# A macaron transformer block on eight cores: order of the first loads, and the products that fill TensorE's opening

## The chip, the cores and the metric

The kernel runs on one Trainium2 chip, on all 8 of its cores, each with its own share of the tokens. The metric is the device time in microseconds of the slowest core. The engines go by their names in the profile: PE is TensorE (PEld its weight loads), DVE VectorE, ACT ScalarE, POOL GpSimd, SP SyncE, whose queue issues most of the transfers.

## The reference

The input is x of 2 rows x 1024 tokens x 256 features, float32. Three blocks follow each other, each with a residual:

```python
x = x + 0.5 * ffn(layernorm(x))
x = x + attn(layernorm(x))
x = x + 0.5 * ffn(layernorm(x))

def ffn(x):                                  # 256 -> 1024 -> 256
    x = fwht(x * SU_ug) / SCALE              # normalised Walsh-Hadamard transform
    x_up = x @ W_up.T * (Wscale_ug[:INTER] * SCALE)
    x_gate = x @ W_gate.T * (Wscale_ug[INTER:] * SCALE)
    x = jax.nn.silu(x_gate) * x_up
    x = fwht(x * SU_dp) / SCALE
    return x @ W_down.T * (Wscale_dp * SCALE)
```

The attention has 16 heads of 128, causal, with ALiBi slopes as bias. Both feed-forward blocks use the same weights.

## The kernel before

Four cores share one of the two rows. Each core computes the first feed-forward block and the keys for all 1024 tokens of its row, in two groups of 512, and then attention and the second feed-forward block for its own 256 tokens. Most matrix products are made of three products of a high and a low part (`mm3`, lines 69 to 71), so that weights and activations are split first: ScalarE writes the high part, VectorE the low part.

The order of the work is written out by hand: `schedule()` lists steps, and every engine walks the same list `SCHEDULE` and does its own part of each step, with semaphores between them. An engine does its instructions strictly in this order, so one that waits holds up all that it has behind it.

The opening, up to the first gate/up product, is this:

- SyncE issues its first 15 loads before it walks the list: `xs` in two parts of two token tiles each (line 1036; 256 KB each, semaphores `x_in[0]` and `x_in[1]`), three of the eight blocks of the gate and up weights `raw_ug` (line 1033, `load_ug`, 256 KB each), the down weights `raw_dn` in one piece of 1 MB (line 1039), the other five blocks of `raw_ug`, the scales `ws_rows`, the second half of `xs` and the causal bias. ScalarE issues the load of `small` (line 1440, 141 KB: the identity, the Hadamard matrix, signs and scales).
- VectorE writes zeros to `own_x`, a buffer that is not used until much later, and TensorE multiplies them: `warm_up`, four products of 128x128 by 128x512 in float32 into `bank[0]` (line 1352). In the trace each product is two records.
- `ln1_stats` (VectorE, line 497) takes the statistics of the first two tiles, GpSimd raises the variance to the power -0.5 (line 511), `ln1_apply` (VectorE, line 541) normalises into `y`. `ln1_turn` transposes `y` on TensorE with the identity from `small` (line 554, four products) and splits it with the signs (ScalarE line 563, VectorE line 574). VectorE takes the statistics of the next two tiles ahead of its part of that split.
- `had1` multiplies by the Hadamard matrix (TensorE line 617, eight products of 256 columns) and splits the result into `ffn_y_t` (ScalarE line 625, VectorE line 631).
- `ug_hi` and `ug_lo` split a block of `raw_ug` (ScalarE line 1446, VectorE line 1740). `up_gate` 0 to 7 multiplies `ffn_y_t` with the eight blocks. The first two blocks are done for the first half of the tokens and then for the second.
- `dn_sum` begins the Hadamard transform of the down weights on VectorE (line 1621). Its first two pieces stand ahead of VectorE's part of the second `had1`.

Of the kernel before, what the change touches and what calls it, by code (L numbers as in the profile page):

```python
# [29 lines left out]
P = 128  # L30
# [28 lines left out]
LEAD = 4  # L59
RAW = 3  # L60
PROBS = 3
WARM_UP = 4
LAG = 3
ALONE = 4

# [31 lines left out]
def schedule():  # L97

    out = []
    add = lambda *step: out.append(step)  # L100
# [23 lines left out]
    add("ln1_apply", 0)  # L124
    add("ln1_stats", 1)
    add("ln1_turn", 0)
    add("ug_hi", 0)
    add("ln1_apply", 1)
    add("ug_lo", 0)
# [263 lines left out]


SCHEDULE = schedule()


# [33 lines left out]
def item_no(*item):  # L431
    return ITEMS.index(item)
# [341 lines left out]
def build(nc, x, ug, dn, ws_dp, wq, wk, wv, wo, c_small, c_bias, out):  # L774
    spill = nc.dram_tensor("w_dn_spill", [P, 2 * JC * D], F32).ap()
    whole = ExitStack()
    with whole:
# [3 lines left out]
        bank = [b[:, :] for b in psum]  # L781


        small = sb("small", [P, 2 * P + NV])
# [16 lines left out]
        own_x = sb("own_x", [P, QT, D])  # L801
# [42 lines left out]
        with ExitStack() as first:  # L844
            fb = lambda n, shape, dt=F32: first.enter_context(nc.sbuf_tensor(n, shape, dt))
            xs, y1 = fb("xs", [P, KT, D]), fb("y1", [P, TT, D])
# [13 lines left out]
        small_in, dn_in = sem("small_in"), sem("dn_in")  # L860
        ug_in = [sem(f"ug_in{n}") for n in range(JC)]
        x_in, bias_in = [sem(f"x_in{n}") for n in range(4)], sem("bias_in")
# [36 lines left out]
        def fold_bank(n):  # L899
            return bank[6 + n % 2]  # L900
# [36 lines left out]
        def raw_split(kind, pair):  # L937
            return raw_qk[:, "qk".index(kind) * RAW_PAIRS + pair, :]
# [77 lines left out]
        def last_score(quad):  # L1016
            return through(PIECES, lambda e: e[0] // KT == quad)
# [3 lines left out]
        @block.sync  # L1021
        def _(sp):
            w_views = {"q": wq, "k": wk, "v": wv, "o": wo}

            def load_weight(n):
                if n >= RAW:
                    sp.wait_ge(w_lo, n - RAW + 1)
                kind, pair = WEIGHTS[n]
                sp.dma_start(w_raw[:, n % RAW, :], w_views[kind][pair])\
                    .then_inc(w_in[n % RAW], 16)  # L1030

            def load_ug(j):
                sp.dma_start(raw_ug[:, j, :], ug[j]).then_inc(ug_in[j], 16)

            for n in range(2):
                sp.dma_start(xs[:, 2 * n:2 * n + 2, :], x[n]).then_inc(x_in[n], 16)
            for n in range(3):
                load_ug(n)
            sp.dma_start(raw_dn[:, :, :], dn).then_inc(dn_in, 16)
            for j in range(3, JC):  # L1040
                load_ug(j)
            sp.dma_start(ws_rows[:, :], ws_dp).then_inc(ws_in, 16)
            for n in range(2, 4):
                sp.dma_start(xs[:, 2 * n:2 * n + 2, :], x[n]).then_inc(x_in[n], 16)
            sp.dma_start(bias[:, :], c_bias).then_inc(bias_in, 16)

            for kind, *a in SCHEDULE:
                if kind == "fold_lo" and a[0] == JC // 2 - 1:
                    sp.wait_ge(fold_lo, len(FOLDS))
                    sp.dma_start(spill, w_dn.bitcast(F32).rearrange("p a j o -> p (a j o)"))\  # L1050
                        .then_inc(spilled, 16)
                elif kind == "first_weights":
                    sp.wait_ge(fold_lo, len(FOLDS))
                    sp.wait_ge(ug_lo, JC)
                    for pair in range(RAW_PAIRS):
                        for kind in "qk":
                            sp.dma_start(raw_split(kind, pair), w_views[kind][pair])\
                                .then_inc(raw_w_in[kind, pair], 16)
                    for n in range(RAW):
                        load_weight(n)  # L1060
                elif kind == "weight" and WEIGHTS.index(tuple(a)) + RAW < len(WEIGHTS):
                    load_weight(WEIGHTS.index(tuple(a)) + RAW)
                elif kind == "finish" and a[1] == 1:
                    sp.wait_ge(x1_done, 2 * (a[0] + 1))
                    for i in range(HG):
                        sp.dma_start(own_x[i * OWN:(i + 1) * OWN, a[0], :], xs[0:OWN, a[0] * HG + i, :])\
                            .then_inc(own_in, 16)
                elif kind == "scores" and a[0] == 2 * KT:
                    sp.wait_ge(ffn1.up_done, G * JC)
                    for j in range(ALONE):  # L1070
                        sp.dma_start(raw_ug2[:, j, :, :, :].rearrange("p k c n -> p (k c n)"), ug[j]).then_inc(ug2_in, 16)
                elif kind == "scores" and a[0] == (QUADS - 1) * KT + 1:
                    sp.wait_ge(item_done, item_no("q", QUADS - 1, PAIRS - 2, None) + 1)
                    for k in range(2):
                        sp.dma_start(raw_qk[:, k, :], wv[PAIRS - 2 + k]).then_inc(late_v_in, 16)
                    sp.wait_ge(s_done, last_score(QUADS - 2))
                    sp.wait_ge(spilled, 16)
                    sp.dma_start(w_dn2.bitcast(F32).rearrange("p a j o -> p (a j o)"), spill)\
                        .then_inc(dn2_in, 16)
                elif kind == "finish2":  # L1080
                    sp.wait_ge(y_out, a[0] + 1)
                    sp.dma_start(out[a[0] * P:(a[0] + 1) * P, :], out_sb[:, a[0], :]).then_inc(out_done, 16)
            sp.wait_ge(out_done, 16 * QT)
            sp.wait_ge(spilled, 16)
# [53 lines left out]
        def _(pe):  # L1138
# [208 lines left out]
            def warm_up():  # L1347

                pe.wait_ge(zeros_set, 1)
                zeros = own_x[:, :, :].rearrange("p t d -> p (t d)")  # L1350
                for _ in range(WARM_UP):
                    nc.tensor.matmul(bank[0], zeros[:, 0:P], zeros, start=True, stop=True)

            def fold(k):
                pe.wait_ge(dn_paired, 2 * (k + 1))
                if k == 0:
                    pe.wait_ge(ffn1.had_lo, DC * 2)
                elif k >= 2:
                    pe.wait_ge(fold_lo, k - 1)
                nc.tensor.matmul(fold_bank(k), raw_had[:, :],  # L1360
                                 sum_dn[:, 2 * k:2 * k + 2, :].rearrange("p j o -> p (j o)"),
                                 start=True, stop=True).then_inc(fold_ps, 1)

            for kind, *a in SCHEDULE:
                if kind == "warm_up":
                    warm_up()
                elif kind == "dn_fold":
                    fold(*a)
                elif kind == "ln1_turn":
                    if a[0] == 0:  # L1370
# [66 lines left out]

        @block.scalar
        def _(act):
            act.dma_start(small[:, :], c_small).then_inc(small_in, 16)  # L1440
            act.wait_ge(halves_set, 1)
            nc.scalar.activation(scrap[:, :], minus_half[:, :], ACT.Silu)

# [445 lines left out]
```

## Time and profile before

| | us |
|---|---|
| median of 3 runs | 287.71 (287.43 to 287.96) |
| the profiled execution, its own time | 287.59 |
| its span on the slowest core | 285.6 (the cores: 284.1 to 285.6) |
| TensorE busy | 276.4, 97% of the span |
| VectorE, ScalarE, GpSimd busy | 181.1, 144.4, 73.5 |

The span runs from the first to the last instruction of a core; the execution's own time is 2.0 us longer. A record of a matrix product shows its start closely, while its end is modelled, so the distance between starts tells the pace. The granted clock is 1.00 for all eight cores as a mean of the whole span. A timeline row gives the start, the length and what ended the idle time before it.

### The profile page before, as it was taken

The page shows a single profiled execution, that of the slowest core. Times are in us where ns is not written, and L with a number is a line of the kernel's source. Part 1 is how long each engine was busy: PE and PEld are TensorE (multiplying, and loading weights), DVE is VectorE, ACT ScalarE, POOL GpSimd, SP SyncE. Part 2 cuts the span into 40 slices and gives each one's busy share as a digit, 9 for nine tenths or more (in the row PEclk, how much of TensorE's full clock was granted, in tenths as well). Part 3 has the DMA queues.
Part 4 walks back from the last instruction along what each step waited for, and adds up shares of the span by engine and source line. Part 5 has one row for each costly group of instructions (what it writes and reads, how often), then busy time and mean ns, then how long its engine had stood idle before and what let it go on. Part 6 is the DMA issues. An engine that isn't in the chain of part 4 may idle for free.

```text
span 285.6 us, 4848 instructions; the slowest of 8 cores (284.1 to 285.6 us)
## 1 busy us (share of the span) xinstructions
PE 276.4 (97%) x1764; PEld 246.1 (86%) x1764; DVE 181.1 (63%) x451; ACT 144.4 (51%) x328; POOL 73.5 (26%) x87
## 2 busy tenths in 40 slices
PE   7799999999999899999999999999999999999995
PEld 3688789788889689889889899899888889989995
DVE  4789995775346768788447678446784485423552
ACT  2565535257425276788445766226673265333551
POOL 1000002016001236484157631015465132000000
PEclk9999999999999999999999999999999999999999
DMA  6970003951100004221023260001871000000001
GB/s 168 306 229 0 1 0 150 273 149 39 37 2 0 18 3 110 73 76 39 2 73 110 77 184 2 0 0 39 234 236 47 0 1 2 0 2 0 0 2 37
DMA packets 8470, 19.45 MB, mean 68 GB/s; under 512 B 1024, under 2 KB 1792, under 8 KB 8064
## 3 DMA queue, kind: packets, MB, share of 16 engines
q1 hardware_dynamic: 8304, 19.01, 22.9%
q8 instruction: 14, 0.23, 0.3%
q10 hardware_dynamic: 144, 0.14, 0.2%
q14 instruction: 8, 0.07, 0.1%
HBM read 16.53 MB, written 2.36 MB: 66 GB/s over the span
## 4 chain that ended last, share of the span: by engine, by line
PE 85%; DVE 6%; DMA 4%; issue 1%; ACT 1%; SPq 1%; POOL 0%; DVEq 0%
PE bank L69 24%; PE bank L71 23%; PE bank L70 23%; PE bank L1188 5%; DMA raw_dn<-in_dn 4%; PE bank L725 3%; DVE prob L1692 1%; PE bank L1317 1%; PE bank L1360 1%; PE bank L1204 1%; DVE p_t L1707 1%; PE bank L554 1%; PE bank L617 1%; PE bank L1343 1%; PE bank L1263 1%
## 5 line engine op out<-in xcount | busy, mean ns | idle before, releaser
L1119 POOL TENSOR_SCALAR prob<-prob,inv_sum 128x128 f32<-128x128 f32 (+7 forms) x32 | 23.9, 748 | 90.2 <-DVE inv_sum L1803 90.1
L1113 POOL TENSOR_TENSOR w_split<-w_raw,w_split 128x512 fp32r<-128x512 f32 x26 | 33.4, 1292 | 21.1 <-ACT w_split L1474 21.1
L69 PE MATMUL bank<-keys,q_abs 128*128 128x512 f32 (+2 forms) x88 | 31.6, 359 | 0.1
L71 PE MATMUL bank<-keys,q_abs 128*128 128x512 f32 (+2 forms) x88 | 30.7, 349 | 0.0
L70 PE MATMUL bank<-keys,q_abs 128*128 128x512 f32 (+2 forms) x88 | 30.6, 348 | 0.0
L1520 ACT ACTIVATE p_t<-bank 128x384 fp32r<-128x384 f32 (+3 forms) x48 | 21.4, 472 | 17.9 <-PE bank L1188 17.9
L69 PE MATMUL bank<-p_t,value 128*128 128x512 f32 (+2 forms) x80 | 29.9, 374 | 0.2 <-DVE p_t L1707 0.2
L1501 ACT ACTIVATE prob<-prob,minus_max 128x128 f32<-128x128 f32 (+7 forms) x32 | 24.7, 773 | 9.7 <-DVE minus_max L1692 9.5
L71 PE MATMUL bank<-p_t,value 128*128 128x512 f32 (+2 forms) x80 | 28.9, 361 | 0.0
L70 PE MATMUL bank<-p_t,value 128*128 128x512 f32 (+2 forms) x80 | 28.8, 360 | 0.0
L69 PE MATMUL bank<-ffn_y_t,w_ug 128*128 128x512 f32 (+1 forms) x72 | 27.5, 382 | 1.1 <-DVE ffn_y_t L631 1.1
L1707 DVE TENSOR_TENSOR p_t<-bank,p_t 128x384 fp32r<-128x384 f32 (+3 forms) x48 | 24.1, 529 | 6.8 <-ACT p_t L1520 6.8
L1675 DVE TENSOR_SCALAR bank<-bank 128x512 f32<-128x512 f32 (+3 forms) x48 | 25.8, 555 | 1.3 <-PE bank L71 1.3
L71 PE MATMUL bank<-ffn_y_t,w_ug 128*128 128x512 f32 (+1 forms) x72 | 26.6, 369 | 0.0
L70 PE MATMUL bank<-ffn_y_t,w_ug 128*128 128x512 f32 (+1 forms) x72 | 26.6, 369 | 0.0
L1714 DVE TENSOR_TENSOR mixed<-bank,mixed 128x512 fp32r<-128x512 f32 x12 | 8.3, 691 | 23.1 <-ACT mixed L1529 23.0
L1188 PE MATMUL bank<-small,prob 128*128 128x128 f32 x144 | 21.1, 273 | 0.7 <-DVE p_t L1707 0.4
L1188 PEld LDWEIGHTS bank<-small,prob 128*128 128x128 f32 x144 | 16.7, 140 | 2.5 <-issue 1.1
L662 DVE SCALAR_TENSOR_TENSOR ffn_hid<-bank,small,ffn_silu 128x512 f32<-128x512 f32 x16 | 12.0, 747 | 9.8 <-PE bank L71 7.9
L69 PEld LDWEIGHTS bank<-keys,q_abs 128*128 128x128 f32 x88 | 16.6, 189 | 1.7 <-DVE q_abs L1665 0.3
L71 PEld LDWEIGHTS bank<-keys,q_abs 128*128 128x128 f32 x88 | 16.5, 188 | 1.8
L70 PEld LDWEIGHTS bank<-keys,q_abs 128*128 128x128 f32 x88 | 16.6, 189 | 1.4
(175 smaller groups left out, 721.6 us busy)
## 6 DMA issues: line engine op xcount, KB each, us to landing
raw_ug<-in_ug SPq DMA_DIRECT2D x12, 256.0 KB, 6.7
w_dn_spill<-q_abs SPq DMA_DIRECT2D x1, 2048.0 KB, 9.6
w_raw<-in_wo SPq DMA_DIRECT2D x8, 256.0 KB, 2.7
q_abs<-w_dn_spill SPq DMA_DIRECT2D x1, 2048.0 KB, 11.2
w_raw<-in_wv SPq DMA_DIRECT2D x6, 256.0 KB, 2.9
w_raw<-in_wq SPq DMA_DIRECT2D x6, 256.0 KB, 2.7
w_raw<-in_wk SPq DMA_DIRECT2D x6, 256.0 KB, 2.6
xs<-in_x SPq DMA_DIRECT2D x4, 256.0 KB, 7.7
```

The lines of the kernel that those rows point to most:

```text
L69: nc.tensor.matmul(out, lhs[HI], rhs[HI], start=start, stop=False, **kw)
L70: nc.tensor.matmul(out, lhs[HI], rhs[LO], start=False, stop=False, **kw)
L71: return nc.tensor.matmul(out, lhs[LO], rhs[HI], start=False, stop=stop, **kw)
L662: nc.vector.scalar_tensor_tensor(self.hid[:, n % 2, :], self.up_ps[n % 2][:, 0:self.tokens], self.vec[:, j:j + 1], self.silu[:, n % 2, :], ...
L725: last = self.nc.tensor.matmul(out_ps[m % 2][:, cols], self.raw_ug[:, n, kind, c, :], self.raw_y[:, c, cols], start=c == 0, stop=c == DC - 1)
L1113: nc.gpsimd.tensor_tensor(split(*a, LO), w_raw[:, n % RAW, :], split(*a, HI).bitcast(F32), ALU.subtract).then_inc(w_lo, 1)
L1119: nc.gpsimd.tensor_scalar(row, row, inv_sum[:, u % KT:u % KT + 1], 1.0, ALU.mult, ALU.mult)\
L1188: last = nc.tensor.transpose(turn_bank(k)[:, i * P:(i + 1) * P], prob[:, u % PROBS, t * P:(t + 1) * P], ident[:, :])
L1501: nc.scalar.activation(row, row, ACT.Exp, scale=-1.0, bias=minus_max[:, g:g + 1], accum_out=row_sum[:, g:g + 1]).then_inc(exp_done, 1)
L1520: nc.scalar.activation(turned_place(u, n, HI)[:, tiles, :], turned[:, tiles, :], ACT.Copy)\
L1675: nc.vector.tensor_scalar(ps, ps, CLIP, -CLIP, ALU.min, ALU.max).then_inc(clip_done, 1)
L1707: nc.vector.tensor_tensor(turned_place(u, n, LO)[:, tiles, :], turned[:, tiles, :], turned_place(u, n, HI)[:, tiles, :].bitcast(F32), ALU. ...
```

## The change

Four things change.

1. The load of `small` moves from ScalarE's queue to SyncE's, between the two parts of `xs`.
2. SyncE then issues only the first block of `raw_ug` and waits until the first part of `xs` has landed; the other blocks and all later loads come after that wait, in the order of before.
3. The warm-up has three products instead of four.
4. A new step `keep_warm` stands behind the first `ln1_turn`: TensorE multiplies the same zeros in three products of 128x128 by 128x128 into `bank[1]`, with no wait of its own.

```diff
--- before.py
+++ after.py
@@ -59,7 +59,7 @@
 LEAD = 4
 RAW = 3
 PROBS = 3
-WARM_UP = 4
+WARM_UP = 3
 LAG = 3
 ALONE = 4
 
@@ -124,6 +124,7 @@
     add("ln1_apply", 0)
     add("ln1_stats", 1)
     add("ln1_turn", 0)
+    add("keep_warm", 3)
     add("ug_hi", 0)
     add("ln1_apply", 1)
     add("ug_lo", 0)
@@ -1032,9 +1033,12 @@
             def load_ug(j):
                 sp.dma_start(raw_ug[:, j, :], ug[j]).then_inc(ug_in[j], 16)
 
-            for n in range(2):
-                sp.dma_start(xs[:, 2 * n:2 * n + 2, :], x[n]).then_inc(x_in[n], 16)
-            for n in range(3):
+            sp.dma_start(xs[:, 0:2, :], x[0]).then_inc(x_in[0], 16)
+            sp.dma_start(small[:, :], c_small).then_inc(small_in, 16)
+            sp.dma_start(xs[:, 2:4, :], x[1]).then_inc(x_in[1], 16)
+            load_ug(0)
+            sp.wait_ge(x_in[0], 16)
+            for n in range(1, 3):
                 load_ug(n)
             sp.dma_start(raw_dn[:, :, :], dn).then_inc(dn_in, 16)
             for j in range(3, JC):
@@ -1351,6 +1355,12 @@
                 for _ in range(WARM_UP):
                     nc.tensor.matmul(bank[0], zeros[:, 0:P], zeros, start=True, stop=True)
 
+            def keep_warm(products):
+
+                zeros = own_x[:, :, :].rearrange("p t d -> p (t d)")
+                for _ in range(products):
+                    nc.tensor.matmul(bank[1][:, 0:P], zeros[:, 0:P], zeros[:, 0:P], start=True, stop=True)
+
             def fold(k):
                 pe.wait_ge(dn_paired, 2 * (k + 1))
                 if k == 0:
@@ -1364,6 +1374,8 @@
             for kind, *a in SCHEDULE:
                 if kind == "warm_up":
                     warm_up()
+                elif kind == "keep_warm":
+                    keep_warm(*a)
                 elif kind == "dn_fold":
                     fold(*a)
                 elif kind == "ln1_turn":
@@ -1437,7 +1449,6 @@
 
         @block.scalar
         def _(act):
-            act.dma_start(small[:, :], c_small).then_inc(small_in, 16)
             act.wait_ge(halves_set, 1)
             nc.scalar.activation(scrap[:, :], minus_half[:, :], ACT.Silu)
```

On SyncE the first loads stand like this before (`xs` are the tokens, `raw_ug` the gate/up blocks, `raw_dn` the down weights):

```order
L1036 DMA xs<-in_x 128x512 x2
L1033 DMA raw_ug<-in_ug 128x512 x3
L1039 DMA raw_dn<-in_dn 128x2048
L1033 DMA raw_ug<-in_ug 128x512 x5
L1042 DMA ws_rows<-in_ws_dp 128x256
```

and so after:

```order
L1036 DMA xs<-in_x 128x512
L1037 DMA small<-in_c_small 128x282
L1038 DMA xs<-in_x 128x512
L1034 DMA raw_ug<-in_ug 128x512
L1034 DMA raw_ug<-in_ug 128x512 [waits x_in0]
L1034 DMA raw_ug<-in_ug 128x512
L1043 DMA raw_dn<-in_dn 128x2048
L1034 DMA raw_ug<-in_ug 128x512 x5
L1046 DMA ws_rows<-in_ws_dp 128x256
```

`small` has come in as the second load, and a wait for x's first part now stands ahead of the second gate/up block and of everything below it.

On TensorE, from the warm-up to the first Hadamard products, before:

```order
L1352 MATMUL bank<-own_x 128x512 [waits zeros_set]
L1352 MATMUL bank<-own_x 128x512 x3
L554 MATMUL bank<-small,y 128x128 [waits ln1_y_done,small_in]
L554 MATMUL bank<-small,y 128x128 x3
L617 MATMUL bank<-signed,had 128x256 [waits ln1_lo_done,had_set]
L617 MATMUL bank<-signed,had 128x256
```

and after:

```order
L1356 MATMUL bank<-own_x 128x512 [waits zeros_set]
L1356 MATMUL bank<-own_x 128x512 x2
L555 MATMUL bank<-small,y 128x128 [waits ln1_y_done,small_in]
L555 MATMUL bank<-small,y 128x128 x3
L1362 MATMUL bank<-own_x 128x128 x3
L618 MATMUL bank<-signed,had 128x256 [waits ln1_lo_done,had_set]
L618 MATMUL bank<-signed,had 128x256
```

One wide product has gone from the warm-up, and three small ones stand between the transposes of `y` and the first product that waits for VectorE's signed tile. The rest of TensorE's list, and those of VectorE and GpSimd, are unchanged but for line numbers.

## Rows read from the trace of the kernel before

**Rows 1.** Busy time by windows, core 1: window, length, busy us (xcount) per engine, clock, DMA.

```profile
12.10:30.00 17.90, 17.89 (x104) 15.76 (x105) 16.32 (x29) 10.71 (x21) 0.00 (x0) 1.00 0.40 135
```

**Rows 2.** Spans of the cores and their mean granted clock.

```profile
core 0: 285.6 us, clock 1.000
core 1: 285.6 us, clock 1.000
...
core 3: 284.1 us, clock 1.000
```

**Rows 3.** Timeline, core 1: start us, us, engine line op out<-in [idle before <-releaser].

```profile
0.73 0.86 SPq L1036 DMA_DIRECT2D xs<-in_x  x2
0.73 0.41 ACTq L1440 DMA_DIRECT2D small<-in_c_small  x1
...
3.05 0.43 SPq L1039 DMA_DIRECT2D raw_dn<-in_dn  x1
...
5.06 0.75 DVE L497 BATCH_NORM_STATS2 ln_stats<-xs 128x6 f32<-128x256 f32 x2 [3.67 <-DMA xs<-in_x]
...
8.08 0.63 PE L554 MATMUL bank<-small,y 128*128 128x128 f32 x4
...
9.81 1.19 PE L617 MATMUL bank<-signed,had 128*128 128x256 f32 x8 [1.10 <-DVE signed L574]
...
12.11 0.36 PE L69 MATMUL bank<-ffn_y_t,w_ug 128*128 128x256 f32 x1 [0.68 <-DVE ffn_y_t L631]
...
13.34 1.29 DVE L1621 TENSOR_TENSOR sum_dn<-raw_dn 128x512 f32<-128x512 f32 x2
...
14.97 0.76 DVE L631 TENSOR_TENSOR ffn_y_t<-bank,ffn_y_t 128x256 fp32r<-128x256 f32 x2 [0.34 <-ACT ffn_y_t L625]
```

**Rows 4.** Timeline of core 3, the opening.

```profile
1.44 5.18 PE L1352 MATMUL bank<-own_x 128*128 128x512 f32 x8 [1.44 <-DVE own_x L1735]
...
3.84 0.75 DVE L497 BATCH_NORM_STATS2 ln_stats<-xs 128x6 f32<-128x256 f32 x2 [2.45 <-DMA xs<-in_x]
...
6.86 0.63 PE L554 MATMUL bank<-small,y 128*128 128x128 f32 x4 [0.23 <-DVE y L541]
...
10.89 0.36 PE L69 MATMUL bank<-ffn_y_t,w_ug 128*128 128x256 f32 x1 [0.68 <-DVE ffn_y_t L631]
...
12.55 0.69 DVE L1621 TENSOR_TENSOR sum_dn<-raw_dn 128x512 f32<-128x512 f32 x1 [0.34 <-DMA raw_dn<-in_dn]
```

**Rows 5.** Timeline of core 0, the opening.

```profile
3.63 0.75 DVE L497 BATCH_NORM_STATS2 ln_stats<-xs 128x6 f32<-128x256 f32 x2 [2.25 <-DMA xs<-in_x]
...
7.32 0.60 PE L554 MATMUL bank<-small,y 128*128 128x128 f32 x4
...
11.33 0.36 PE L69 MATMUL bank<-ffn_y_t,w_ug 128*128 128x256 f32 x1 [0.68 <-DVE ffn_y_t L631]
...
13.66 1.29 DVE L1621 TENSOR_TENSOR sum_dn<-raw_dn 128x512 f32<-128x512 f32 x2 [1.01 <-DMA raw_dn<-in_dn]
...
15.76 0.36 PE L69 MATMUL bank<-ffn_y_t,w_ug 128*128 128x256 f32 x1 [0.40 <-DVE ffn_y_t L631]
```

**Rows 6.** Timeline of core 1, the warm-up on TensorE.

```profile
1.44 6.56 PE L1352 MATMUL bank<-own_x 128*128 128x512 f32 x8 [1.44 <-DVE own_x L1735]
...
5.87 0.33 PEld L1352 LDWEIGHTS bank<-own_x 128*128 128x128 f32 x1 [0.52 <-issue]
...
6.73 0.33 PEld L1352 LDWEIGHTS bank<-own_x 128*128 128x128 f32 x1 [0.52 <-issue]
```

**Rows 7.** DMA view of core 1, 0 to 25 us in 40 slices.

```profile
GB/s 0 0 10 82 131 380 398 108 3 279 315 249 419 361 328 301 380 233 89 246 243 367 393 370 334 300 402 357 265 393 256 0 0 26 0 0 0 0 0 0
```

**Rows 8.** Views by tile, core 1, in turn: xs to 7 us, raw_dn, w_raw.

```profile
DMA to landing us min/median/max: 4.3/4.5/4.7
...
DMA to landing us min/median/max: 9.4/9.4/9.4
...
DMA to landing us min/median/max: 2.6/2.7/4.1
```

## The prediction

> **What bounds the kernel now.** I read the views from coarse to fine. The busy time by windows has TensorE at work for 17.89 of the 17.90 us after 12.1 us [rows 1]. So from about 12 us on TensorE is the bound, and the opening decides only when that stream starts. Next I set each core's span beside its own opening.
>
> On core 1 the opening reads in the timeline [rows 3]: x's first part (x0 below) lands and releases the statistics at 5.06, the four transposes start at 8.08, the first Hadamard products at 9.81, the first gate/up product at 12.11. From the landing to the transposes are 3.02 us, from there to the first gate/up product 4.03 us, 7.05 us in all. Core 3 repeats this: 3.84, 6.86, 10.89, again 7.05 us [rows 4]. Its stream starts 1.22 us before core 1's, and its span, 284.1 against 285.6, is 1.5 us shorter [rows 2]. An earlier start thus reaches the end of the span about one for one. From the first gate/up product to the end are 273.5 us on core 1 and 273.2 on core 3.
>
> Two other things can take the place of x0. The first is the warm-up: on core 0 x0 is in at 3.63, but the transposes start only at 7.32, behind the warm-up [rows 5], 0.67 us later than the 3.02 us would give. The second is the down weights: on core 0 VectorE sits idle for 1.01 us until they land at 13.66, and TensorE then waits again, for the second half's y, until 15.76 [rows 5]. That is why core 0, 0.8 us ahead of core 1 at its first gate/up product, still ends at 285.6. On core 1 the down weights are in at 3.05 + 9.4 = 12.5 and are asked for at 13.34 [rows 3, 8].
>
> **x0 and the constants.** Before, x0 and the constants are both issued at 0.73, from two engines [rows 3], and x0 takes 4.3 us to land on core 1 [rows 8]. After, the constants stand behind x0 on SyncE. The traffic row has 380 to 398 GB/s once the transfers are under way [rows 7], so 141 KB of constants are 0.37 us that x0 no longer shares. That is the small end of the gain. The large end comes from the 256 KB loads of the attention weights, which travel nearly alone, 2.6 to 2.7 us to landing [rows 8]: x0 would be in at 3.4, 1.65 us sooner. A loss is excluded, since nothing is added ahead of x0 or beside it; no gain at all is rival 2. Between 3.4 and 5.04 I take 4.2, the middle: core 3's x0 came 1.2 us before core 1's under the same load, so the late cores lack more than the share of the constants, and I expect about half of it to go. Gain at the landing on the slowest cores: 0.85 us.
>
> **The warm-up.** Three wide products instead of four: each is two records, which start 0.85 us apart on core 1 up to 6.73 [rows 6], the 1.2 GHz level. The last two of eight go, and what is left ends at 6.73 at the latest; before, they held TensorE until 8.00 there. With x0 in at 4.2 the transposes are ready at 4.2 + 3.02 = 7.22, 0.5 us after the warm-up; four products would have held them until 8.0. So the gain needs both edits, and the warm-up caps it at 8.08 - 6.73 = 1.35 us.
>
> **The three small products.** By columns a 128x128 product is a quarter of a wide one, 0.43 us at 1.2 GHz and 0.21 at 2.4: three are 0.64 us at the higher level. They fall into the 1.10 us in which TensorE waits for VectorE's first signed tile [rows 3] and cost nothing there. At 1.2 GHz they take 1.28 us and push the Hadamard products (rival 1). They write a bank that no one else uses yet.
>
> **The queue and its new wait.** SyncE issues x's second part (x1) and the first gate/up block some 0.45 us later than before. VectorE is done with the first normalisation at 7.9 on core 1 and asks for x1 then, where it had landed at 1.2 + 4.7 = 5.9 [rows 8]; 0.85 us earlier and 0.45 us later still leave 0.6 us. Then SyncE waits for x0, and behind it are queued gate/up blocks 1 to 7, the down weights, the row of scales, x's second half and the causal bias. Ahead of the wait 0.9 MB are queued. The traffic row adds up to 0.7 MB by 5.6 us (slices of 0.625 us) and would reach 0.9 at about 6.3. A block issued at 4.2 to 4.7 has its first packets about 1.1 us later (0.73 to the third slice [rows 7]), at 5.8: the transfer engines do not run dry, and the later loads keep their landing times. The bounds are 0 and, with a gap, 0.5 us later for the down weights. I take 0. On core 1 the down weights have 0.84 us in hand at VectorE, VectorE then waits another 0.34 us for ScalarE [rows 3], and TensorE has 0.2 us more: 1.4 us. With 0.85 gained, 0.55 are left, so even the worse bound fits there. ScalarE loses an issue of 0.41 us ahead of its table load, where nobody waits.
>
> **The sum.** Core 1 in the profiled execution: 285.6 - 0.85 = 284.7 us of span. The time lay 2.0 us above the span (287.59 against 285.6), giving 286.75; the median of the runs is 0.12 above that execution, giving **286.9 us**. What is late next: where x0 was already early, the down weights (core 3's VectorE waits 0.34 us for them [rows 4]) and the end of the warm-up. Both floors lie at 284.1 to 284.2 of span, so 286.3 us is the best case.
>
> **Rival 1: the clock is lost.** On core 1 the last two records of the warm-up are the first short ones: 6.73 to the end at 8.00 is 1.28 us, against 1.70 for a pair before [rows 6]. So TensorE reached 2.4 GHz only after 6.73. On core 3 all eight took 5.18 us against 6.56, so the rise came earlier there [rows 4, 6]. After, TensorE on a core like core 1 falls idle at 6.73, before its clock has risen. If it then stays at 1.2 GHz, transposes and small products take 0.88 + 1.28 us where 1.73 lie between the first transpose and the Hadamard products (+0.43), and the eight Hadamard records take 0.24 us each instead of 0.12, six of them on the path (+0.7): 1.15 us, and up to 1.4 more if twelve gate/up records also start low. The change is slower than before from the point where x0 gains less than these 1.15 us. With the small end of x0's gain: 287.7 - 0.37 + 1.15 = 288.5 us. For it speaks that the rise lay behind 6.73 on core 1; against it that the gap is only 0.5 us and that the small products follow the transposes at once.
>
> The Trainium skill, TensorE: Matmul & The Clock Gate, section "Part 4: PE-mode transpose", says that transposes do not count as activity for the full clock the way matmuls do. By that rule the transposes at 7.2 would not stand in for the missing warm-up products, and 288.5 would be the outcome on a core like core 1; without it 286.9 stands. In this trace the rise fell into warm-up products on cores 1 and 3, so no row here tests the rule.
>
> **Rival 2: x0 is as late as before.** The late landing on core 1 comes with a hole in the traffic (108 and 3 GB/s between 4.4 and 5.6 us [rows 7]). If the hole is tied to the time or to the other cores, and one core's x0 still falls into it, that landing stays near 5.0: 287.6 us, no change. The change would then not do what it says.
>
> **Rival 3: the down weights decide.** If one core of eight gets them at 13.6, as core 0 did, its span is 285.5 however early its x0 is: 287.5 us, no change. For it speaks that it has happened here; against it that cores 1 and 3 had them 1.1 us earlier.
>
> **Chances.** Forecast 0.50, with its own range 286.3 to 287.1 (x0 in at 3.7 to 4.4 on the slowest core). Rival 2 0.20, rival 3 0.18, rival 1 0.09, something else 0.03. A measurement of this kernel can tell about 0.2% from no change, 0.6 us: below 287.1 counts as faster, above 288.3 as slower. Faster 0.50, same 0.41 (rivals 2, 3 and the rest), slower 0.09. The range leaves out most of rival 1 and the last of the best case: 286.3 to 288.0.
>
> **What would show it.** Right: the statistics start at 3.4 to 4.4 on every core, the transposes 3.02 us later or at the end of the warm-up, the first gate/up product 4.03 us after them, the end of the span 273.3 us after that. Rival 1: Hadamard records more than 0.2 us apart. Rival 2: a core with statistics at 5.0. Rival 3: VectorE idle for the down weights for over 0.8 us and a second wait of TensorE at about 15 us. I am wrong altogether if spans stop following the start of the gate/up products.

## The result, and the profile after

| | before | after |
|---|---|---|
| median of 20 runs, us | 287.81 | 287.19 |
| ratio of the times | | 0.9981 (0.9975 to 0.9987) |
| span of the slowest core in the profiled execution | 285.6 | 285.2 |

The medians are 0.62 us apart, and by the ratio the change makes the kernel 0.19% faster (0.13% to 0.25%). Forecast were 0.8 us and 286.9 us, with a range of 286.3 to 288.0. A few executions, here and in the experiments, ran at 303 to 320 us with a lower clock on one die or both; the medians and ratios go without them.

The slowest core is now core 7, and TensorE is busy for 276.2 us of its span, the same 97%. The spans, from the view of all cores, which answers to [rows 2]:

```profile
core 1: 284.5 us, clock 0.998
...
core 5: 283.8 us, clock 1.000
...
core 7: 285.2 us, clock 1.000
```

Before, the cores lay between 284.1 and 285.6; now between 283.8 and 285.2. The busy time by windows of core 7 (columns as in [rows 1]) shows that TensorE has no idle time once its stream runs, but here that is after 16 us, not after 12:

```profile
16.00:30.00 14.00, 14.00 (x73) 11.89 (x73) 12.82 (x21) 8.60 (x15) 0.00 (x0) 1.00 0.28 97
```

Why after 16, core 7's timeline shows; it answers to [rows 3, 5]:

```profile
1.44 5.07 PE L1356 MATMUL bank<-own_x 128*128 128x512 f32 x6 [1.44 <-DVE own_x L1746]
...
3.92 0.75 DVE L498 BATCH_NORM_STATS2 ln_stats<-xs 128x6 f32<-128x256 f32 x2 [2.54 <-DMA xs<-in_x]
...
6.94 0.63 PE L555 MATMUL bank<-small,y 128*128 128x128 f32 x4 [0.43 <-DVE y L542]
...
7.41 0.83 PE L1362 MATMUL bank<-own_x 128*128 128x128 f32 x6
...
8.68 1.19 PE L618 MATMUL bank<-signed,had 128*128 128x256 f32 x8 [0.43 <-DVE signed L575]
...
10.98 0.36 PE L69 MATMUL bank<-ffn_y_t,w_ug 128*128 128x256 f32 x1 [0.68 <-DVE ffn_y_t L632]
...
13.69 1.29 DVE L1632 TENSOR_TENSOR sum_dn<-raw_dn 128x512 f32<-128x512 f32 x2 [1.40 <-DMA raw_dn<-in_dn]
...
15.80 0.36 PE L69 MATMUL bank<-ffn_y_t,w_ug 128*128 128x256 f32 x1 [0.79 <-DVE ffn_y_t L632]
```

x0 is in at 3.92 and the transposes start 3.02 us later, and TensorE has been idle for 0.43 us by then: the warm-up is out of the way. The small products take 0.83 us and end before 8.68, when the first Hadamard product can start. The first gate/up product comes at 10.98, 1.13 us before core 1's of before. Then VectorE waits 1.40 us for the down weights, until 13.69, and TensorE 0.79 us for the second half's y, until 15.80. That is where core 7 loses what x0 gave it. Without that wait the second half would start at about 14.86, 3.9 us after the first half, as it did on core 1 before (12.11 to 16.03) and does on core 3 now (10.98 to 14.86).

Core 1, the slowest before together with core 0, has x0 1.29 us earlier and its first gate/up product 1.28 us earlier, and no late down weights; its span of 284.5 is 1.1 us shorter:

```profile
3.77 0.75 DVE L498 BATCH_NORM_STATS2 ln_stats<-xs 128x6 f32<-128x256 f32 x2 [2.38 <-DMA xs<-in_x]
...
10.83 0.36 PE L69 MATMUL bank<-ffn_y_t,w_ug 128*128 128x256 f32 x1 [0.68 <-DVE ffn_y_t L632]
```

Core 4 has the latest x0 of the eight:

```profile
4.13 0.75 DVE L498 BATCH_NORM_STATS2 ln_stats<-xs 128x6 f32<-128x256 f32 x2 [2.74 <-DMA xs<-in_x]
...
11.19 0.36 PE L69 MATMUL bank<-ffn_y_t,w_ug 128*128 128x256 f32 x1 [0.68 <-DVE ffn_y_t L632]
```

From 4.13 to 11.19 are 7.06 us, with the transposes at 7.15: the same steps as before. Core 3 shows two smaller effects; the rows answer to [rows 4]:

```profile
3.35 0.75 DVE L498 BATCH_NORM_STATS2 ln_stats<-xs 128x6 f32<-128x256 f32 x2 [1.97 <-DMA xs<-in_x]
...
6.63 0.75 DVE L498 BATCH_NORM_STATS2 ln_stats<-xs 128x6 f32<-128x256 f32 x2 [0.41 <-DMA xs<-in_x]
6.72 0.94 PE L555 MATMUL bank<-small,y 128*128 128x128 f32 x4
...
10.98 0.36 PE L69 MATMUL bank<-ffn_y_t,w_ug 128*128 128x256 f32 x1 [0.68 <-DVE ffn_y_t L632]
```

x0 is in at 3.35, but the second statistics wait 0.41 us for x1. The transposes start at 6.72, right behind the warm-up, and take 0.94 us instead of 0.63, since part of them runs at 1.2 GHz (in a run below where all of them do, they take 1.08). Together they turn 7.05 us from x0 to the first gate/up product into 7.63. The traffic of core 7, again 0 to 25 us in 40 slices, as in [rows 7]:

```profile
GB/s 0 0 3 187 363 183 141 33 161 364 344 305 236 213 295 288 249 351 269 180 265 285 272 252 385 356 313 352 367 397 374 197 13 26 0 0 0 0 0 0
```

The hole of before is there again: the slices from 3.1 to 5.0 us have 183, 141 and 33 GB/s. x0 gets through ahead of it, x1 does not: it lands at 6.7 on this core.

### The profile page after: what moved, and what is told of

It reads as the page before. It is cut to its first block, busy times and chain, and to the rows that moved or that the text cites. A ratio compares the mean times of both kernels' runs of the same rounds, so it can differ in the third digit from the quotient of the medians.

```text
span 285.2 us, 4856 instructions; the slowest of 8 cores (283.8 to 285.2 us)
## 1 busy us (share of the span) xinstructions
PE 276.2 (97%) x1768; PEld 246.3 (86%) x1768; DVE 181.1 (63%) x451; ACT 144.4 (51%) x328; POOL 73.5 (26%) x87
## 4 chain that ended last, share of the span: by engine, by line
PE 85%; DVE 6%; DMA 4%; issue 1%; ACT 1%; SPq 0%; POOL 0%; DVEq 0%
PE bank L69 24%; PE bank L71 23%; PE bank L70 23%; PE bank L1192 5%; DMA raw_dn<-in_dn 3%; PE bank L726 3%; DVE prob L1703 1%; PE bank L1321 1%; PE bank L1370 1%; DMA xs<-in_x 1%; PE bank L1208 1%; DVE p_t L1718 1%; PE bank L555 1%; PE bank L618 1%; PE bank L1347 1%
```

## Experiments

Each ratio goes against the kernel before, timed beside the kernel in question. The twelve kernels form three groups of four, in the order below, each group on a chip of its own. Only the last group has the changed kernel in it, so for the first eight its 0.9981 comes from another measurement, and differences of 0.001 against it are within the noise. One execution of each kernel was profiled. Theory A, formed from the two traces: x0 is early because the constants no longer share the transfers with it, the shorter warm-up lets TensorE use that, and the slowest core is now one that waits for the down weights. Its rivals stand in the expectations.

### The wait on SyncE taken away

```diff
-            sp.wait_ge(x_in[0], 16)
```

> The changed kernel without SyncE's wait for x's first part; all else stays. Theory A (x's first part, x0, comes sooner because the constants no longer share the transfer engines with it): x0 lands at 3.3 to 4.1 us as in the changed kernel, and the time is the changed kernel's 287.2 within 0.2. Theory B (x0 comes sooner because the second to eighth gate/up blocks are held back): x0 is back at 4.7 to 5.0 on some cores, and the time is 287.7. If the wait delays the down weights, they land sooner here than 11.9 to 13.7, and the time is below 287.0.

Measured: 287.47 us, ratio 0.9990 (0.9973 to 1.0008). Theory A's 287.2 within 0.2 is missed by 0.07 us. In the profile the statistics start at 3.2 to 4.2 us on all cores, as with the wait; the latest is core 1:

```profile
4.17 0.75 DVE L498 BATCH_NORM_STATS2 ln_stats<-xs 128x6 f32<-128x256 f32 x2 [2.78 <-DMA xs<-in_x]
```

Theory B is out: holding back the gate/up blocks is not what brings x0 forward. Nor does the wait delay the down weights: issued at 3.5 us here, they land at 11.9 to 14.0, no sooner than with it. Whether the wait is worth anything for the time this run doesn't tell; it is taken up below.

### The constants on ScalarE's queue again

```diff
-            sp.dma_start(small[:, :], c_small).then_inc(small_in, 16)
...
+            act.dma_start(small[:, :], c_small).then_inc(small_in, 16)
             act.wait_ge(halves_set, 1)
```

> The changed kernel with the constants loaded from ScalarE's queue again, beside x0; the wait stays. Theory A: x0 and the constants land together again, x0 0.3 us later at the least and at 4.7 to 5.0 on some cores; 287.5 to 287.7. Theory B: x0 stays at 3.3 to 4.1 and the time at 287.2.

Measured: 288.07 us, ratio 1.0008 (0.9990 to 1.0027). No gain is left, with the short warm-up and the wait in place. Core 5 of this run, timeline:

```profile
4.99 0.75 DVE L498 BATCH_NORM_STATS2 ln_stats<-xs 128x6 f32<-128x256 f32 x2 [3.60 <-DMA xs<-in_x]
...
8.01 0.63 PE L555 MATMUL bank<-small,y 128*128 128x128 f32 x4 [1.87 <-DVE y L542]
...
12.06 0.36 PE L69 MATMUL bank<-ffn_y_t,w_ug 128*128 128x256 f32 x1 [0.68 <-DVE ffn_y_t L632]
...
14.33 1.29 DVE L1632 TENSOR_TENSOR sum_dn<-raw_dn 128x512 f32<-128x512 f32 x2 [0.96 <-DMA raw_dn<-in_dn]
```

x0 comes at 4.99, like core 1's 5.06 before [rows 3], and the same 3.02 and 4.05 us follow. So the place of the constants is what moves x0. All profiles of this document bear it out: the latest of the eight x0 is in at 4.99 to 5.11 us in the three with the constants on ScalarE's queue (before, this run, and the one with the loads of before), and at 4.05 to 4.54 in the eleven with the constants on SyncE's. The time is above the 287.5 to 287.7 that I expected. One reason is in the rows: the down weights come as late as 14.33 on this core, for they are issued behind the wait for x0, at 5.8 us instead of 4.2 to 5.0 in the changed kernel. Another is a fall of the clock, in three of the twelve timed executions; it is taken up in "Without the small products, beside the changed kernel".

### Four wide products again

```diff
-WARM_UP = 3
+WARM_UP = 4
```

> The changed kernel with four wide warm-up products again. Theory A: the transposes wait for the warm-up's end, 7.3 to 8.0 us by the time at which the clock rises, instead of 6.5 to 7.2; the first gate/up product comes 0.6 to 0.9 us later on most cores; 287.6, nearly all of the gain is gone although the loads are the changed kernel's. If only the down weights decide, they cover this: 287.3.

Measured: 287.64 us, ratio 0.9992 (0.9972 to 1.0011). That is theory A's 287.6, but the interval takes in the changed kernel's 0.9981 as well, so the time alone decides nothing. Core 0 of this run:

```profile
1.44 6.73 PE L1356 MATMUL bank<-own_x 128*128 128x512 f32 x8 [1.44 <-DVE own_x L1746]
...
3.48 0.75 DVE L498 BATCH_NORM_STATS2 ln_stats<-xs 128x6 f32<-128x256 f32 x2 [2.09 <-DMA xs<-in_x]
...
8.01 0.60 PE L555 MATMUL bank<-small,y 128*128 128x128 f32 x4
...
12.02 0.36 PE L69 MATMUL bank<-ffn_y_t,w_ug 128*128 128x256 f32 x1 [0.68 <-DVE ffn_y_t L632]
```

x0 is in at 3.48, as early as anywhere, yet the transposes wait until 8.01 for the warm-up, and the first gate/up product comes at 12.02. Cores 2, 4 and 6 wait for the warm-up in the same way, by 0.4 to 1.5 us; on the other four x0 + 3.02 is later than its end, so it is half of the cores and not most, as I had expected. The slowest core of this profile, core 7 with 285.8, is none of them: its down weights come at 14.26. On the cores where x0 is earliest the warm-up does take the gain away.

### The new warm-up with the loads of before

```diff
-WARM_UP = 4
+WARM_UP = 3
...
     add("ln1_turn", 0)
+    add("keep_warm", 3)
```

> The kernel before with the new warm-up (three wide products, three small ones), its loads untouched. Theory A: x0 lands at 3.6 to 5.0 as before and still decides on the slowest core; the cores whose x0 is early gain, the slowest does not: 287.7, no change. Rival (the clock is lost when the warm-up is cut and x0 is late): a core whose TensorE idles over 1 us ahead of the transposes has Hadamard records 0.2 us apart, and the time is 288.5 or more.

Measured: 287.97 us, ratio 1.0008 (0.9988 to 1.0027), no change. Core 3 of this run:

```profile
5.11 0.75 DVE L498 BATCH_NORM_STATS2 ln_stats<-xs 128x6 f32<-128x256 f32 x2 [3.72 <-DMA xs<-in_x]
...
8.12 0.63 PE L555 MATMUL bank<-small,y 128*128 128x128 f32 x4 [1.75 <-DVE y L542]
...
12.16 0.36 PE L69 MATMUL bank<-ffn_y_t,w_ug 128*128 128x256 f32 x1 [0.68 <-DVE ffn_y_t L632]
```

x0 decides as before (5.11, 8.12, 12.16). TensorE sat idle for 1.75 us ahead of these transposes, and they still took 0.63 us: its clock had risen in the warm-up and stayed up. The rival did not show in this profile, but it did in the timed executions: in five of the twelve one or two cores have a mean granted clock of 0.994 over their span, and one of these is the slowest core each time (286.0 to 286.7). Those five have a median of 288.49 us, the other seven 287.62, where the kernel before has 287.64. What 0.994 stands for is read from a trace further down; no trace shows where in these executions the clock fell. Either way, no gain comes from the new warm-up alone, and with the run before it each edit alone gives nothing that can be measured.

### The sums of the down weights later

```diff
-    add("dn_sum", 0)
-    add("dn_sum", 1)
     add("had1", 1)
     add("up_gate", 1, 0)
     add("consts")
     add("ug_hi", 2)
     add("ug_lo", 2)
+    add("dn_sum", 0)
+    add("dn_sum", 1)
```

> The changed kernel with VectorE's first two sums of the down weights taken behind its part of the second Hadamard step and behind the split of gate/up block 2, so that no product waits for the down weights. Theory A (x's first part is early on all cores now, and the slowest core is the one whose down weights land last, at 13.0 to 14.3 us): TensorE's second wait at 15 us is gone on all cores, the second half's first product comes 3.87 us after the first half's everywhere, the slowest span is 284.5 to 285.0 and the time 286.7 to 287.0, below the changed kernel's 287.2. Theory C (what is left above the floor lies elsewhere, in the stores of the output at the end, which take 3.0 to 3.5 us after the last product): the time stays at 287.2.

Measured: 287.08 us, ratio 0.9971 (0.9959 to 0.9983). The slowest span is 284.8, and its five times lie between 287.00 and 287.30, where the changed kernel's run from 286.87 to 287.72. Core 0 of this run:

```profile
11.04 0.36 PE L69 MATMUL bank<-ffn_y_t,w_ug 128*128 128x256 f32 x1 [0.70 <-DVE ffn_y_t L632]
...
14.92 0.28 PE L69 MATMUL bank<-ffn_y_t,w_ug 128*128 128x256 f32 x1
...
15.28 0.68 DVE L1632 TENSOR_TENSOR sum_dn<-raw_dn 128x512 f32<-128x512 f32 x1
```

Its down weights landed only at 14.1 us (issued at 4.4, 9.7 us on the way). With the order of the changed kernel TensorE would have waited until about 16.2 (2.1 us from the landing to the second half, as on core 7 above). Here the second half starts at 14.92, 3.88 us after the first, and VectorE takes the sums at 15.28. On all eight cores the second half starts 3.87 or 3.88 us after the first. This is the direct evidence that the down weights were the next bound. In time the gain over the changed kernel's 0.9981 is within the noise. The median is 0.08 above the 286.7 to 287.0 that I expected; VectorE waited 0.4 to 0.7 us for x1 here on three cores, which put the first gate/up products at up to 11.28.

### The down weights one block later

```diff
+            load_ug(3)
             sp.dma_start(raw_dn[:, :, :], dn).then_inc(dn_in, 16)
-            for j in range(3, JC):
+            for j in range(4, JC):
```

> The changed kernel with the down weights issued one gate/up block (256 KB) later. Theory A: they land some 0.6 to 0.7 us later, the wait of VectorE decides on most cores, and the time is 287.7 to 287.9. Theory C: 287.2 to 287.3.

Measured: 288.58 us, ratio 1.0018 (1.0008 to 1.0028). The direction is theory A's, the size is not: I expected 0.7 to 0.9 us less. Core 7 of this run:

```profile
10.93 0.36 PE L69 MATMUL bank<-ffn_y_t,w_ug 128*128 128x256 f32 x1 [0.67 <-DVE ffn_y_t L632]
...
14.59 1.29 DVE L1633 TENSOR_TENSOR sum_dn<-raw_dn 128x512 f32<-128x512 f32 x2 [2.33 <-DMA raw_dn<-in_dn]
...
16.69 0.36 PE L69 MATMUL bank<-ffn_y_t,w_ug 128*128 128x256 f32 x1 [1.72 <-DVE ffn_y_t L632]
```

VectorE waits 2.33 us, TensorE 1.72 us. All eight cores have their first sums at 13.8 us or later (13.76 to 14.59); in the next run, on the same chip, they lie at 12.4 to 13.9. On average 256 KB ahead cost 1.2 us, not 0.65.

### Without the small products

```diff
-    add("keep_warm", 3)
```

> The changed kernel without the three small products. If the clock of TensorE does not need them, the Hadamard records stay 0.12 us apart on all cores and the time is 287.2 within 0.2. If they hold the clock, some core has records 0.2 us apart and a first gate/up product 1.1 us late, and the time is 287.9 or more.

Measured: 287.70 us, ratio 0.9994 (0.9985 to 1.0003). In the profile the first Hadamard step takes 1.18 to 1.20 us on all eight cores, the full pace. Core 0 shows more:

```profile
6.72 1.02 PE L554 MATMUL bank<-small,y 128*128 128x128 f32 x4
...
8.76 1.19 PE L617 MATMUL bank<-signed,had 128*128 128x256 f32 x8 [1.02 <-DVE signed L574]
```

Its warm-up was slow to the end (six records in 5.49 us), the transposes at 6.72 took 1.02 us, most of it at the low pace, and then, with no small products, the Hadamard products ran at full pace. So on this core the clock rose all the same. The time agrees with neither reading, so this run left the question open.

### Almost no warm-up

```diff
-WARM_UP = 3
+WARM_UP = 1
...
-    add("keep_warm", 3)
```

> The changed kernel with one wide product in the warm-up and no small ones: this prices the low clock. TensorE idles from 3.1 us to the transposes at 6.3 to 7.1. If the clock then stays at 1.2 GHz through the transposes and Hadamard products (rival 1 of the prediction), the first gate/up product comes 0.7 to 1.2 us late on every core and more products are slow behind it: 288.3 to 290. If the clock costs nothing here: 287.1.

Measured: 288.94 us, ratio 1.0032 (1.0021 to 1.0043). Core 5 of this run:

```profile
6.63 1.09 PE L554 MATMUL bank<-small,y 128*128 128x128 f32 x4 [3.12 <-DVE y L541]
...
9.03 2.04 PE L617 MATMUL bank<-signed,had 128*128 128x256 f32 x8 [1.31 <-DVE signed L574]
...
12.10 0.55 PE L69 MATMUL bank<-ffn_y_t,w_ug 128*128 128x256 f32 x1 [0.17 <-DVE ffn_y_t L631]
```

The transposes take 1.09 us instead of 0.63, the Hadamard products 2.04 instead of 1.19. From the transposes to the first gate/up product are 5.47 us instead of 4.03, 1.44 us more. Not all of that is the clock. VectorE takes the second statistics ahead of its part of the signed tile, and on this core x1 keeps it waiting:

```profile
7.24 0.75 DVE L497 BATCH_NORM_STATS2 ln_stats<-xs 128x6 f32<-128x256 f32 x2 [0.75 <-DMA xs<-in_x]
```

On core 3 of the same run x1 is in time:

```profile
6.86 1.08 PE L554 MATMUL bank<-small,y 128*128 128x128 f32 x4 [3.34 <-DVE y L541]
...
11.91 0.36 PE L69 MATMUL bank<-ffn_y_t,w_ug 128*128 128x256 f32 x1 [0.17 <-DVE ffn_y_t L631]
```

Here the way is 5.05 us long, and so it is on cores 4, 6 and 7 within 0.01, with x1 in time or 0.2 us late. The low clock costs 1.02 us there, and the late x1 of cores 0, 1, 2 and 5 (waits of 0.69 to 0.75 us) another 0.4. Where the first twelve gate/up products are slow too, as on core 5, the second half starts up to 1.2 us later still: 5.03 us after the first half instead of 3.87. This is rival 1 of the prediction made real, and its price.

### The changed kernel again

> The changed kernel itself, as a measure for the three beside it. Theory A: a ratio of 0.998 to the kernel before, x0 in by 3.3 to 4.2 us on all cores, and the slowest core or cores among those with the down weights after 13.0 us.

Measured: 287.77 us beside 287.87, ratio 0.9990 (0.9978 to 1.0002). The interval reaches from 0.22% faster to no change, and takes in the first measurement's 0.9981; by itself this second measurement does not show a gain. Its slowest cores had the down weights at 13.3 to 14.1. Core 5:

```profile
4.54 0.75 DVE L498 BATCH_NORM_STATS2 ln_stats<-xs 128x6 f32<-128x256 f32 x2 [3.16 <-DMA xs<-in_x]
...
7.80 0.75 DVE L498 BATCH_NORM_STATS2 ln_stats<-xs 128x6 f32<-128x256 f32 x2 [0.39 <-DMA xs<-in_x]
...
14.06 1.29 DVE L1632 TENSOR_TENSOR sum_dn<-raw_dn 128x512 f32<-128x512 f32 x2 [0.82 <-DMA raw_dn<-in_dn]
```

x0 at 4.54 is later than in any core of the first profile, x1 is 0.39 us later than it is wanted, and the down weights follow at 14.06. My expectation of x0 by 4.2 missed here.

### x's second part ahead of the constants

The edit of "The sums of the down weights later", and:

```diff
             sp.dma_start(xs[:, 0:2, :], x[0]).then_inc(x_in[0], 16)
-            sp.dma_start(small[:, :], c_small).then_inc(small_in, 16)
             sp.dma_start(xs[:, 2:4, :], x[1]).then_inc(x_in[1], 16)
+            sp.dma_start(small[:, :], c_small).then_inc(small_in, 16)
```

> The sums of the down weights taken later, as in the run with that edit alone, and also x's second part issued ahead of the constants. In that run x's second part landed at 6.4 to 7.1 us on six cores, and where it came after about 6.4 the second statistics and all behind them were late by up to 0.6 us. Theory A: x's second part lands sooner on most cores, the first gate/up product comes by 10.7 to 11.2 us everywhere, and the ratio is 0.9965, the lowest of all. If it meets the same hole in the traffic anyway, the ratio stays at 0.997.

Measured: 286.95 us, ratio 0.9965 (0.9953 to 0.9976), where the changed kernel beside it has 0.9990 (0.9978 to 1.0002). The two edits together are worth 0.8 us over the changed kernel, and their intervals do not meet. How much of it is x1's place the time doesn't tell, for the later sums alone had 0.9971 (0.9959 to 0.9983). The spans of this run:

```profile
core 1: 284.4 us, clock 0.998
...
core 6: 284.6 us, clock 0.999
```

All eight cores lie between 284.4 and 284.6. x1 now lands at 4.0 to 4.8 us on every core, and VectorE waits for it nowhere; in the run with the later sums alone it came after 6.3 on six of eight. What is next shows on core 0:

```profile
7.19 0.66 PE L555 MATMUL bank<-small,y 128*128 128x128 f32 x4 [1.17 <-DMA small<-in_c_small]
...
15.48 0.69 DVE L1632 TENSOR_TENSOR sum_dn<-raw_dn 128x512 f32<-128x512 f32 x1
```

The transposes have waited for the constants, until 7.19, 0.3 us beyond x0 + 3.02. The down weights are in at about 14.5 on this core and hold up nobody.

### Without the small products, beside the changed kernel

The edit of "Without the small products".

> The changed kernel without the three small products, once more beside the changed kernel. In the first run every core had its clock up by 7.6 us and Hadamard records 0.12 us apart, yet the ratio was 0.9994 (0.9985 to 1.0003). If the small products are worth nothing, both ratios agree within 0.0005 here. If they are worth 0.1%, this one is again the higher by 0.001, with slow Hadamard records on some core.

Measured: 287.78 us, ratio 0.9993 (0.9978 to 1.0008), against the changed kernel's 0.9990. In time they can't be told apart. The profile tells more. Core 6:

```profile
8.73 1.76 PE L617 MATMUL bank<-signed,had 128*128 128x256 f32 x8 [1.10 <-DVE signed L574]
```

The Hadamard products take 1.76 us instead of 1.19. The windows of that core:

```profile
9.10:12.40 3.30, 3.13 (x15) 2.75 (x15) 2.88 (x7) 2.19 (x5) 0.00 (x0) 0.50 1.00 284
12.50:20.00 7.50, 6.77 (x56) 6.54 (x55) 5.21 (x11) 3.59 (x8) 0.00 (x0) 1.00 0.96 303
```

The granted clock (the column behind POOL) is 0.50 from 9.1 to 12.4 us, the 1.2 GHz level, and 1.00 from 12.5; ahead of that, the transposes at 7.00 had run at full pace (0.63 us). The same happened on core 0 from 9.8 us and on core 3 from 8.8, for 3.4 us each. What TensorE had done before the fall: the transposes, 1.10 us of nothing (1.40 on core 3), and a few Hadamard products. In the spans of this run the three cores stand out:

```profile
core 3: 285.5 us, clock 0.994
...
core 6: 286.2 us, clock 0.993
```

Core 0 has 0.994 as well, the other five 0.999 or 1.000. That is what a fall should leave in the mean: half of the clock for 3.4 us of 285 is 0.6%. (The low pace ahead of the first rise leaves nothing: in the run with almost no warm-up the column reads 1.00 while the Hadamard products are slow.) So the mean clock tells of such a fall in every timed execution, also where no trace was kept:

| kernels | cores with 0.994 or less |
|---|---|
| small products, constants on SyncE's queue (the changed kernel and six of the runs) | 0 of 736, in 92 executions |
| three wide products, without the small ones (two runs) | 39 of 184, in 18 of 23 executions |
| small products, constants on ScalarE's queue (two runs) | 13 of 192, in 8 of 24 executions |
| the kernel before, four wide products, beside the twelve | 7 of 696, in 6 of 87 executions |

The run with almost no warm-up has none on 56 cores. So with the early x0 the small products keep a clock that has risen from falling again; the table shows it, where the three profiled cores alone would not. With a late x0, when TensorE is idle for up to 1.9 us ahead of the transposes, they do not always. The 39 cores have spans of 285.5 us in the mean, where the other cores of the two runs have 284.9. That this is hardly seen in the time has a reason in the profile: on core 6, the slowest of this run, the late down weights (14.6 us) cover the loss.

### Without the wait, beside the changed kernel

The edit of "The wait on SyncE taken away".

> The changed kernel without SyncE's wait, once more beside the changed kernel. If the wait is worth nothing, both ratios agree within 0.0005. If it keeps x's second part or the down weights from being late, this one is higher by 0.001 and the down weights land later than 13.5 us on two or more cores in the profile.

Measured: 287.89 us, ratio 0.9998 (0.9985 to 1.0010), against 0.9990 (0.9978 to 1.0002). The first run without the wait had 0.9990 where the changed kernel, measured apart, had 0.9981. Both differences favour the wait, and both are inside the intervals. In this profile x1 is late on cores 0 and 6 (VectorE waits 0.63 and 0.51 us for it), but in the changed kernel's of the same group it is late on five. The down weights come at 13.5 us or later on four cores (13.50 to 14.22), in that of the changed kernel on two. So the sign that I had named is there, but the changed kernel shows it too. That the wait helps is likely and not shown.

## Why the forecast held, and which of its steps did not

**What bounds the kernel.** The opening sets the start, and from there to the last product everything is fixed. In the profile after, the product that starts the second half and the last product of the kernel are 266.3 to 266.5 us apart on all eight cores, as before. The end of the span comes 3.0 to 3.5 us after the last product. With this and the waits for the down weights, the 273.3 us that the prediction gives from the first gate/up product to the end were 273.3 to 274.2.

**x0 and the constants.** Right, and the size came out: 4.2 us forecast for the slowest core, 4.1 measured. That the constants' place does it, and not the wait, the first two experiments show. The size has luck in it. The working has a reason for 0.37 us, the constants' share of the traffic; the rest was the middle between two bounds. On the latest core x0 came 0.9 us sooner, in the second profile of the changed kernel 0.5 (4.54), and what makes up the part beyond 0.37 no run shows.

**The warm-up.** Right: with four wide products the transposes wait for it on the cores whose x0 is early, and without the new loads the short warm-up gives nothing. Its end at 6.7 is now the bound where x0 is earliest (core 3).

**The small products.** I costed them at nothing, which holds. But I saw in them only a price, and rival 1 only as a clock that has not risen yet. What the runs without them show is a clock that had risen and falls again, on 39 of 184 cores. That I had not considered.

**The queue.** The term for x1 was wrong. I gave it 0.6 us in hand after 0.45 us of later issue; on core 3 VectorE waits 0.41 us for it, and in the second profile of the changed kernel up to 0.80. With the constants ahead of it x1 mostly lands behind the hole in the traffic: 4.0 to 4.8 us with x1 first, mostly 6.0 to 7.8 with the constants first. For the down weights I had said that their landing times stay, and over the eight cores they do (12.3 to 13.7 before, 11.9 to 13.7 after), though on core 7 they come 1.1 us later than before.

**The sum.** This is the step that failed in size. I took the gain of the slowest core of before, core 1, and carried it through to 284.7. Two errors in it work against each other. Core 1 gained more than its 0.85 us, 1.3 at the first gate/up product, and ends at 284.5. But the maximum moved to core 7, whose x0 gained as well and whose down weights came at 13.69: 285.2. Rival 3 was this mechanism, but I priced it as all or nothing, at 0.18; in fact the latest of the eight down weights is in at 13.6 to 14.6 us in every one of the profiles, and it trims the gain. In the profiled execution that is 0.5 us against the forecast span. That it also makes the difference between 0.8 and 0.62 us in the median is likely: with the later sums, which take it away, the ratio is 0.9971, close to the 0.9972 that the forecast stands for. So the number lies in the stated range, but 287.19 is just beyond the forecast's own 286.3 to 287.1, and above the 287.1 below which I wanted to call it faster.

**Rival 1.** It did not happen in the changed kernel. Its price was 1.15 us in my working and is 1.0 on the way to the first gate/up product; the further 1.4 for slow gate/up products were up to 1.2. On core 3 after, TensorE was still at 1.2 GHz when the warm-up ended, the transposes followed with no gap, and the small products behind them ran at full pace (six records in 0.83 us). The Trainium skill, TensorE: Matmul & The Clock Gate, section "Part 4: PE-mode transpose", says that transposes do not count as activity for the full clock the way matmuls do. The 288.5 us that go with it did not come; but in all runs products of the warm-up stand ahead of the transposes, so the rule itself stays untested.

**Rival 2.** Did not happen; it was out at once with x0 at 3.4 to 4.1.

## What to carry to other kernels

When a metric is the slowest of several cores, sum up every core, not only the one that is slowest before: the gain is the distance to the next bound on the unluckiest core. A small load that is needed later should stand behind all that is needed sooner on the same queue, and an in-order engine should not take up work on a late transfer ahead of work that TensorE waits for. Filler products are worth their place in a hole where TensorE would wait. Whether they are needed one or two profiles can't tell; the mean clock of every core in every timed execution can.

## What the runs showed that I had not expected

- A hole in the traffic of the first loads. On the slowest core of every profile the 0.625 us slices reach 266 to 398 GB/s, and then one or more between 3 and 6 us fall to 3 to 128. With the constants on SyncE's queue, what lands ahead of it is in by about 5 us, what comes behind it mostly after 6. What causes it stays open.
- TensorE's clock can fall back in the opening, from 2.4 to 1.2 GHz for 3.4 us, on three of eight cores in one execution and on none of eight in another, for the same kernel. No idle time ahead of these falls was longer than 1.4 us.
- The stores of the output at the end vary by core. In the profile after they take 2.0 to 2.3 us from issue to landing on cores 0 to 3 and 1.7 to 1.8 on cores 4 to 7. After the last product the former need 3.2 to 3.5 us to the end, the latter 3.0. That is half a microsecond outside the opening, nearly as much as the whole change. It is not tied to these cores: in the second profile of the changed kernel cores 6 and 7 have 2.3.
